# Layer 2 of a compressed interaction network: the order of the four units in a slot, paired by engine or alternating

## The edit

The four units of a slot are issued as VectorE tile 0, ScalarE tile 0, VectorE tile 1, ScalarE tile 1. The bank of each unit stays as it was, the counts that the two engines wait for follow the new order, and the other work stays at its places between the units (the contraction behind the second unit). VectorE's and ScalarE's own orders are not changed.

```diff
@@ scale (ScalarE)
-                act.wait_ge(y_ready, UNITS * G + 4 * s + 2 + tt + 1)
+                act.wait_ge(y_ready, UNITS * G + 4 * s + 2 * tt + 2)
@@ fma (VectorE)
-                    dve.wait_ge(y_ready, UNITS * G + 4 * s + tt + 1)
+                    dve.wait_ge(y_ready, UNITS * G + 4 * s + 2 * tt + 1)
@@ layer2 (TensorE)
-                p, j, tt = u // 20, (u % 20) // 2, u % 2
+                p, j, tt = u // 20, 2 * (u // 4 % 5) + u % 2, u % 4 // 2
...
-                y = l2_ps[:, u % 4, 0:NF[j] * M]
+                y = l2_ps[:, 2 * (j % 2) + tt, 0:NF[j] * M]
```

## What the kernel has to compute

```python
for W in filters:                       # f0, f1, f2
    z = jnp.einsum('bfd,bgd->bfgd', x0, xk).reshape(b, f * g, d)
    cur = jnp.einsum('bpd,pm->bmd', z, W)
    outs.append(cur)
    xk = cur
result = jnp.sum(jnp.concatenate(outs, axis=1), axis=-1)
...
h = jnp.maximum(h @ W_top1 + b_top1, 0.0)
h = jnp.maximum(h @ W_top2 + b_top2, 0.0)
y = h @ W_top3
```

## Baseline

| | |
|---|---|
| time, median of 3 runs | 749.61 us (748.43 to 751.23) |
| the profiled execution: its time, its span | 750.04 us, 748.1 us |
| TensorE busy | 678.0 us (91%) |
| VectorE busy | 555.5 us (74%) |
| GpSimd busy | 537.1 us (72%) |
| ScalarE busy | 486.9 us (65%) |
| ScalarE's scaling (L483) waits for TensorE (L830) | 129.2 us in 122 waits |
| VectorE's sums (L672) wait for TensorE (L830) | 85.5 us in 104 waits |
| TensorE's first matmul of a unit (L828) waits for VectorE (L672) | 6.3 us in 10 waits |
| chain that ended last | PE 53%, POOL 13%, DMA 10%, issue 10%, DVE 7%, ACT 4% |

### Profiler output for the unedited kernel

The page is one execution under the profiler, slowest core; times in us unless marked ns, Lnnn a source line. Parts: engine busy times, 40 slices in busy tenths (PEclk is TensorE's granted clock), DMA queues, the critical chain, the costliest instruction groups (busy, mean ns, idle before and its releaser), DMA issues.

```text
span 748.1 us, 13054 instructions
## 1 busy us (share of the span) xinstructions
PE 678.0 (91%) x3061; PEld 533.5 (71%) x3061; DVE 555.5 (74%) x1549; ACT 486.9 (65%) x1531; POOL 537.1 (72%) x527
## 2 busy tenths in 40 slices
PE   5448999999999999969989999979998999999957
PEld 5315877777767778858866778868876778887737
DVE  4814999999996778848887777958897777986700
ACT  0613787877878867646767876656687876675440
POOL 6672999987689999965669979995665566666600
PEclk9656999999999999989999999999999999999979
DMA  8132722343131312242132211333121211241010
GB/s 258 31 77 59 252 67 58 85 64 101 27 97 11 90 36 64 52 61 80 16 91 32 69 56 30 79 48 87 30 76 40 60 59 29 74 46 29 8 21 1
DMA packets 43597, 47.67 MB, mean 64 GB/s; under 512 B 16951, under 2 KB 27560, under 8 KB 43182
## 3 DMA queue, kind: packets, MB, share of 16 engines
q1 hardware_dynamic: 39198, 45.68, 23.3%
q0 software_dynamic: 4320, 1.11, 2.2%
HBM read 16.70 MB, written 5.63 MB: 30 GB/s over the span
## 4 chain that ended last, share of the span: by engine, by line
PE 53%; POOL 13%; DMA 10%; issue 10%; DVE 7%; ACT 4%; SPq 2%; POOLq 0%; DVEq 0%; ACTq 0%
PE l_ps L828 13%; PE l_ps L830 12%; PE l_ps L829 12%; POOL scaled L386 5%; POOL e_next L360 5%; DVE xd L672 3%; PE l_ps L839 3%; DMA x2q<-x_dram 2%; PE l_ps L845 2%; ACT scaled L483 2%; DMA shifted<-turned_dram 2%; DMA x_dram<-xd 2%; PE l_ps L809 2%; PE l_ps L810 2%; PE l_ps L811 2%
## 5 line engine op out<-in xcount | busy, mean ns | idle before, releaser
L483 ACT ACTIVATE scaled<-l_ps,ep 128x128 f32<-128x128 f32 x1280 | 347.6, 383 | 137.8 <-PE l_ps L830 129.2
L672 DVE SCALAR_TENSOR_TENSOR xd<-l_ps,e_cur,xd 128x128 f32<-128x128 f32 x1152 | 331.2, 344 | 91.7 <-PE l_ps L830 85.5
L386 POOL TENSOR_TENSOR scaled<-scaled 128x512 f32<-128x512 f32 x192 | 246.7, 1308 | 111.7 <-ACT scaled L483 110.5
L828 PE MATMUL l_ps<-w1h,x1h 128*128 128x512 f32 (+1 forms) x640 | 279.6, 437 | 9.1 <-DVE xd L672 6.3
L829 PE MATMUL l_ps<-w1l,x1h 128*128 128x512 f32 (+1 forms) x640 | 252.1, 394 | 0.0
L830 PE MATMUL l_ps<-w1h,x1l 128*128 128x512 f32 (+1 forms) x640 | 251.9, 394 | 0.0
L360 POOL DMA_INDIRECT e_next<-in_tbl,idx_cur x135 | 131.2, 972 | 36.7 <-issue 29.0
L828 PEld LDWEIGHTS l_ps<-w1h,x1h 128*128 128x128 f32 x640 | 123.0, 192 | 45.6 <-DVE xd L672 17.6
L830 PEld LDWEIGHTS l_ps<-w1h,x1l 128*128 128x128 f32 x640 | 122.1, 191 | 26.2
L829 PEld LDWEIGHTS l_ps<-w1l,x1h 128*128 128x128 f32 x640 | 123.0, 192 | 20.2
L388 POOL TENSOR_TENSOR scaled<-scaled 128x512 f32<-128x512 f32 x63 | 80.6, 1302 | 20.4 <-ACT scaled L483 20.2
(11 more groups left out here) (80 smaller groups left out, 444.5 us busy)
## 6 DMA issues: line engine op xcount, KB each, us to landing
shifted<-turned SPq DMA_DIRECT2D x306, 78.0 KB
x2q<-x_dram SPq DMA_DIRECT2D x64, 64.0 KB
x_dram<-xd SPq DMA_DIRECT2D x15, 256.0 KB, 2.5
gs<-in_f SPq DMA_DIRECT2D x1, 2496.0 KB, 16.4
w<-in_f SPq DMA_DIRECT2D x1, 2496.0 KB, 9.3
e_next<-in_tbl,idx_cur POOLq DMA_INDIRECT x135
e_dram<-ep SPq DMA_DIRECT2D x4, 320.0 KB, 2.9
eblk<-e_dram SPq DMA_DIRECT2D x32, 40.0 KB
```

What stands on the lines that cost most here:

```text
L386: nc.gpsimd.tensor_tensor(s[step + 1], s[step], s[step + 1], ALU.add).then_inc(pool_added, 1)
L483: last = nc.scalar.activation(scaled[:, 2 * ja + tt, i * M:(i + 1) * M], l2_ps[:, 2 + tt, i * M:(i + 1) * M], ACT.Copy, scale=ep[:, TPG * ...
L672: nc.vector.scalar_tensor_tensor(out=acc, in0=y, scalar=e_col, in1=acc, op0=ALU.mult, op1=ALU.add).then_inc(fma_done, 1)
L828: nc.tensor.matmul(y, xh, w1h[:, rows], start=True, stop=False)
```

## Timing with the edit

The edit cost 10.7% of the run time.

829.46 us (828.56 to 830.29), where the kernel before took 749.09 us beside it: a ratio of 1.107, 95% interval 1.104 to 1.109. The alternating order costs 80 us.

What follows compares the result with a forecast made beforehand. TensorE, running without a gap, was to be held by the late release of tile 0: 6 us a group, 93 us over 15.5 groups, 78 after existing stalls hide some, giving 828 us, range 785 to 865.

Steps and rivals of the forecast that it cites:

- The slot that it was worked out from: A slot of 4.17 us: second VectorE unit readable near 3.5 us instead of 1.92, next slot not before 5.2, +1.0.
- The term for slots 0, 1 and 9: In each group, the three slots left after slots 2 to 8 were put at +0.5 us together.
- One price for all groups: Every group of 40.7 us was to lose 6 us, over 15.5 groups 93 us.
- the hiding that was forecast: Stalls that exist already hide some of the 93 us lost over all groups, leaving 78.
- the sum: Per group: +1.0 us each for slots 3 to 6, +0.5 each for 2, 7, 8, +0.5 for the others: 6 us.
- The way to the other side: VectorE, behind TensorE in most slots, finds the second unit ready; ScalarE's 129 us of waits shorten: 742 us; faster 0.03.

Runs made afterwards that it cites:

- the paired kernel: The kernel before the change, nothing altered, with VectorE's two units of a slot side by side; 749.09 us beside the changed kernel.

## Review

### Why the prediction was right, and where its terms were off

The main cause, stated outright: the alternating order writes the second unit that VectorE sums later in the slot, VectorE stands still until it is there, and so empties tile 0's bank too late for TensorE's first unit of the next slot. TensorE's idle time before that unit rose from 9.1 to 88.6 us, by 79.5, and the time by 80.4, to 829.46 us. It is shown and not only argued: with nothing but VectorE's order changed, so that four strips and not six stand between the late unit and the release, the alternating kernel took 793.85 us; the same edit of the paired kernel took 756.27, against 750.85 for the paired kernel beside it.

- **The forecast of 828 us (785 to 865), slower, held.** Its mechanism, that a delayed second unit holds back the release of tile 0's bank, is the one that the trace shows.
- **The slot that it was worked out from held term by term.** Forecast: second unit readable 3.5 us into the slot, 1.7 us more to the release, 5.2 us in all against 4.17. Measured in the same slot of a group: 3.55, 1.70 and 5.25 us.
- **The term for slots 0, 1 and 9 was too small.** They were put at 0.5 us together, without a reason given, and lost 1.1 us a group. In the first chunk slot 1 alone went from 2.92 us (137.05 to 139.97) to 3.58 (155.52 to 159.10), +0.66, and with the alternation in these three slots alone the kernel took 770.69 us, 20 more than the kernel before, with these slots 16 us longer. TensorE has only four units to do there, about 2.8 us, so a smaller delay already shows.
- **One price for all groups was wrong, in both directions.** The forecast took 6 us from every group and let existing stalls hide a sixth. Groups without layer 3 lost 7.8 us each (34.8 to 42.6), since their slots were shorter to begin with: slot 5, without layer 3, went from 3.59 us (117.16 to 120.75) to 4.79 (130.50 to 135.29), +1.2 and not +1.0. The later groups lost 4.0 on average. One reason is that in slots with two more layer 3 products TensorE has work in the gap: six such slots went from 26.96 us (235.14 to 262.10) to only 27.64 (273.43 to 301.07). Another is the hiding that was forecast: in the kernel before TensorE stopped twice in slot 8 for ScalarE's copy of fetched embeddings, which was itself waiting for its DMA (its timeline, below), and in the changed kernel these 10 us of stops are gone.

```profile
328.21 1.20 PE L800 MATMUL turn_ps<-ident,tripled 128*117 128x128 f32 x4 [5.97 <-ACT tripled L451]
...
500.64 1.20 PE L800 MATMUL turn_ps<-ident,tripled 128*117 128x128 f32 x4 [4.00 <-ACT tripled L451]
```

- **That the sum came out is partly luck.** From the start of each slot's first unit, over 15 groups: slots 3 to 6 were put at 4.0 us a group and lost 3.7; slots 2, 7 and 8 were put at 1.5 and lost 0.5, or 1.2 with the two stops added back; slots 0, 1 and 9 were put at 0.5 and lost 1.1. The errors cancel: 5.3 us a group, 5.9 with the stops added back, where 6 was forecast.
- **The contraction and the swap both count.** With the contraction moved behind the third unit the alternating kernel took 788.31 us, so its place is about half of the loss; with that and VectorE taking two strips of tile 0 first in all slots it took 779.16. Of the 30 us that remain, 17 lie in slots 0, 1 and 9, where the swap alone is at work; 10 lie in slot 4, in which the sum of a group's two halves falls (L687: its fifteen times took 24.5 us there, 16.0 in the kernel before), and their cause wasn't isolated.
- **The way to the other side** was that VectorE is behind TensorE in most slots, so that the delay is absorbed, and that ScalarE gains. VectorE wasn't behind: its waits for TensorE rose from 85.5 to 152.1 us. ScalarE's did fall, from 129.2 to 98.4 us, but ScalarE didn't set the pace: it has 4% of the chain that ended last in the kernel before and 1% in the changed one.

The gap repeats: 1.03 to 1.05 us before L828 at 125.69, 130.50 and 135.29 in the changed kernel. The Trainium skill says on its page "Perfetto Trace Analysis", section "Optimization Strategy", that a gap of the same size that keeps returning on the engine that should be full can mean too little SBUF or PSUM for the next tile. The trace agrees in part: what TensorE waits for is one of the four PSUM banks that the units take turns in. But the kernel before has the same four and 9.1 us of such idle time, so here the order in which they are filled decides.

### What to carry to other kernels

Where two engines hand banks back and forth, write down the loop for one period: from the unit that the consumer needs next, through the strips that stand before the release, to the producer's next write into that bank. If the consumer alternates between two tiles, both must be written before either can be released, so keep their units side by side, and put other engines' units and other work where the consumer is busy. A consumer with idle time of its own (VectorE at 74% in the kernel before) can still be what the producer waits for, and a gap can be narrowed from either end: here the consumer's order gave back 36 us and the place of other work 41. They don't add up, as both shorten the same loop: together they gave back 50.

### What was not expected of the hardware

The sum of a group's two halves (L687), a VectorE operation with two inputs in SBUF, took 0.68 us at 127.14 in the changed kernel, where GpSimd's addition ended at 127.20, and 1.85 us in the alternating kernel with the contraction behind the third unit and VectorE taking two strips of tile 0 first in all slots, where GpSimd's two additions ran from 115.71 to 118.27, 1.3 us into it. The Trainium skill's page "SBUF — State Buffer", section "SBUF: two separate sides", has VectorE and GpSimd take turns at a shared pair of ports, each holding it for a whole instruction, which applies to a VectorE operation with two SBUF inputs against a GpSimd one that reads SBUF. The trace agrees: the 1.85 us end 0.56 us after GpSimd's addition, about the length of the sum alone. Behind that sum TensorE stopped for 1.65 us. The sum was 1.17 us longer than in the changed kernel, so a collision of VectorE and GpSimd can hold up TensorE where a slot has no slack left; no run separates it.

Moving ScalarE's two units of the paired kernel to the ends of the slot, with VectorE's side by side between them, brought TensorE's wait for VectorE back to 8.6 us and still took 780.21 us: TensorE then waited 19.3 us for ScalarE to free its banks. Between its units ScalarE also copies the pair products that VectorE makes, for which it waited 74.3 us; whether that is why wasn't isolated.
